# A second set of half-row buffers in the graph stage, and a longer pipeline without the unread product in the experts' stage

## The edit

The high and low halves of the hidden rows (ghh) get a second set, used by every other group; it takes the place of a stretch of memory that held raw graph weights earlier, so group 1 waits until those are used. In the experts' stage the product that nobody reads is left out of each segment (the 48 before the first segment stay), and the steps are staggered further: in step i TensorE transposes segment i-1, makes the first product of segment i-3 (before: i-2) and the second of i-5 (before: i-3). hsT and zsT have three buffers instead of two, yin twelve instead of nine. The first product's result alternates between two banks instead of three parts of one, and the transposes' between two banks instead of three. ScalarE normalises ahead of its copy of the weights, which is now of the segment before.

```diff
@@ -44,14 +44,13 @@
 EXP = 32
 EXP_PART = 4
 IDLE_SCATTER = 48
-IDLE_SEGMENT = 1
 EH = 64
 YROW = D + 4
 FSEGS = TILES + EXP - 1
 RIN = 6
 
 SEG_STEP = 6
-YIN = 9
+YIN = 12
 OUTS = 3
 LOADED_GAP = 9472
 EPS = 1e-5
@@ -119,7 +118,7 @@
         PK, PMQ, PG, PGL = PQ, PM, PS, PY
         PH = [PH0, PH1]
         SEG_BANK = [PK, PG]
-        ZS_BANK, O_BANK = [PT, PQ, PQT], [PH0, PH1, PY]
+        ZS_BANK, H_BANK, O_BANK = [PT, PQ], [PM, PS], [PH0, PH1, PY]
 
 
         res = sb("res", [P, TILES, YROW])
@@ -265,9 +264,9 @@
         ffirst_i = sb("ffirst_i", [1, FSEGS], I32, experts)
         yin = [sb(f"yin{i}", [P, YROW], F32, experts) for i in range(YIN)]
         zs = [sb(f"zs{i}", [P, D], F32, experts) for i in range(2)]
-        zsT = [sb(f"zsT{i}", [128, KC, P], F32, experts) for i in range(2)]
+        zsT = [sb(f"zsT{i}", [128, KC, P], F32, experts) for i in range(3)]
         w1s = [sb(f"w1s{i}", [128, KC, EH], F32, experts) for i in range(3)]
-        hsT = [sb(f"hsT{i}", [EH + 1, P], F32, experts) for i in range(2)]
+        hsT = [sb(f"hsT{i}", [EH + 1, P], F32, experts) for i in range(3)]
         orow = [sb(f"orow{i}", [P, D], F32, experts) for i in range(OUTS)]
         omiss = sb("omiss", [P, 1], F32, experts)
         oidx = [sb(f"oidx{i}", [P, 1], I32, experts) for i in range(OUTS)]
@@ -277,7 +276,9 @@
 
         loaded_place = sb("loaded_place", [128, LOADED_GAP // 4])
         fw2 = sb("fw2", [EH + 1, EXP * D])
-        raw_place = sb("raw_place", [128, 4 * GH + 16])
+
+        odd_place = [both(f"ghh_odd{i}", [128, 2, GT]) for i in range(2)]
+        raw_end = sb("raw_end", [128, 64])
         rb_b = sb("rb_b", [P, EXP])
         rwT = sb("rwT", [128, KC, EXP])
         fb1T = sb("fb1T", [EH, EXP])
@@ -299,7 +300,7 @@
         frank = sb("frank", [P, TILES])
         cT = both("cT", [128, 3, GT])
         ghid = [sb(f"ghid{i}", [128, 2, GT]) for i in range(2)]
-        ghh = [both(f"ghh{i}", [128, 2, GT]) for i in range(2)]
+        ghh = [[both(f"ghh{i}", [128, 2, GT]) for i in range(2)], odd_place]
         zt = sb("zt", [P, PAIR, D])
         zT = sb("zT", [128, KC, GT])
 
@@ -1018,9 +1019,12 @@
 
             def graph_hidden_high(g, c):
                 act.wait_ge(n_relu, 2 * g + c + 1)
-                if g:
-                    act.wait_ge(n_Y, 2 * (g - 1) + c + 1)
-                nc.scalar.copy(ghh[c][0][:, :, :], ghid[c][:, :, :]).then_inc(n_hhi, 1)
+                if g >= 2:
+                    act.wait_ge(n_Y, 2 * (g - 2) + c + 1)
+                elif g == 1:
+                    act.wait_ge(gw_lo, 2)
+                    act.wait_ge(gcol_pe, 1)
+                nc.scalar.copy(ghh[g % 2][c][0][:, :, :], ghid[c][:, :, :]).then_inc(n_hhi, 1)
 
             def route_input(g):
                 act.wait_ge(n_sh, g + 1)
@@ -1059,27 +1063,29 @@
                 if live(4):
                     route_input(i - 4)
 
-            act.wait_ge(f_bias, 2)
+            act.wait_ge(f_bias, 3)
             act.wait_ge(r_table, 2)
             act.wait_ge(f_w, 16 * (3 * (EXP // EXP_PART) + 1))
             experts_of = {}
-            for i in range(FSEGS + 2):
+            for i in range(FSEGS + 3):
                 if i < FSEGS:
-                    e = experts_of[i] = act.value_load(fkind_i[0:1, i:i + 1], min_val=0, max_val=EXP - 1)
-                    if i >= 3:
-                        act.wait_ge(f_h, i - 2)
-                    nc.scalar.copy(w1s[i % 3][:, :, :], fw1[:, :, bass.ds(e * EH, EH)]).then_inc(f_w1, 1)
                     act.wait_ge(F_IN[i % YIN], 16 * (i // YIN + 1))
                     if i >= 2:
                         act.wait_ge(f_T, i - 1)
                     y = yin[i % YIN]
                     ident_act(zs[i % 2][:, :], y[:, 0:D], scale=y[:, D:D + 1], bias=y[:, D + 1:D + 2]).then_inc(f_z, 1)
-                if i >= 2:
-                    n = i - 2
+                if 0 <= i - 1 < FSEGS:
+                    n = i - 1
+                    e = experts_of[n] = act.value_load(fkind_i[0:1, n:n + 1], min_val=0, max_val=EXP - 1)
+                    if n >= 3:
+                        act.wait_ge(f_h, n - 2)
+                    nc.scalar.copy(w1s[n % 3][:, :, :], fw1[:, :, bass.ds(e * EH, EH)]).then_inc(f_w1, 1)
+                if i >= 3:
+                    n = i - 3
                     act.wait_ge(f_h, n + 1)
-                    if n >= 2:
-                        act.wait_ge(f_o, n - 1)
-                    nc.scalar.activation(hsT[n % 2][0:EH, :], PM[0:EH, (n % 3) * P:(n % 3 + 1) * P], ACT.Relu,
+                    if n >= 3:
+                        act.wait_ge(f_o, n - 2)
+                    nc.scalar.activation(hsT[n % 3][0:EH, :], H_BANK[n % 2][0:EH, 0:P], ACT.Relu,
                                          bias=fb1T[:, bass.ds(experts_of[n], 1)]).then_inc(f_hTs, 1)
 
         @block_.vector
@@ -1651,7 +1657,7 @@
 
             def graph_hidden_low(g, c):
                 dve.wait_ge(n_hhi, 2 * g + c + 1)
-                nc.vector.tensor_tensor(ghh[c][1][:, :, :], ghid[c][:, :, :], f32(ghh[c][0][:, :, :]), ALU.subtract).then_inc(n_hlo, 1)
+                nc.vector.tensor_tensor(ghh[g % 2][c][1][:, :, :], ghid[c][:, :, :], f32(ghh[g % 2][c][0][:, :, :]), ALU.subtract).then_inc(n_hlo, 1)
 
             def graph_residual(g):
                 dve.wait_ge(n_x, g + 1)
@@ -1769,18 +1775,18 @@
             stepped()
             nc.vector.tensor_tensor(fpos_i[:, :], fpos[:, :], frank[:, :], ALU.add).then_inc(f_posi, 1)
             segment_tables(EXP, P, FSEGS, fkind, fkind_i, ffirst_i, 1, PS)
-            for i in range(2):
+            for i in range(3):
                 nc.vector.memset(hsT[i][EH:EH + 1, :], 1.0).then_inc(f_bias, 1)
 
-            for i in range(1, FSEGS + 3):
+            for i in range(1, FSEGS + 5):
                 if i - 1 < FSEGS:
                     n = i - 1
                     dve.wait_ge(f_T, n + 1)
-                    if n >= 2:
-                        dve.wait_ge(f_h, n - 1)
-                    nc.vector.tensor_copy(zsT[n % 2][:, :, :], chunks(ZS_BANK[n % 3], KC, P)).then_inc(f_zT, 1)
-                if i >= 3:
-                    n = i - 3
+                    if n >= 3:
+                        dve.wait_ge(f_h, n - 2)
+                    nc.vector.tensor_copy(zsT[n % 3][:, :, :], chunks(ZS_BANK[n % 2], KC, P)).then_inc(f_zT, 1)
+                if i >= 5:
+                    n = i - 5
                     y = yin[n % YIN]
                     dve.wait_ge(f_idx, 2 * n)
                     dve.wait_ge(F_IN[n % YIN], 16 * (n // YIN + 1))
@@ -2153,7 +2159,7 @@
                 pe.wait_ge(n_hlo, 2 * g + c + 1)
                 for m in range(2):
                     for j in range(PAIR):
-                        a = mm3(PY[0:P, j * D:(j + 1) * D], at(ghh[c], slice(None), m, slice(j * P, (j + 1) * P)),
+                        a = mm3(PY[0:P, j * D:(j + 1) * D], at(ghh[g % 2][c], slice(None), m, slice(j * P, (j + 1) * P)),
                                 at(g2, slice(None), 2 * c + m, slice(None)), c == 0 and m == 0 and j == 0, c == 1 and m == 1)
                 a.then_inc(n_Y, 1)
 
@@ -2208,45 +2214,43 @@
             mm(PS[:, 0:FSEGS], ones[0:EXP, :], cmp[0:EXP, 0:FSEGS], True, True).then_inc(sort_pe, 1)
 
             pe.wait_ge(f_w, 16 * (3 * (EXP // EXP_PART) + 1))
-            pe.wait_ge(f_bias, 2)
+            pe.wait_ge(f_bias, 3)
             pe.wait_ge(rw_ready, 2)
             pe.wait_ge(r_table, 2)
 
             def idle_product():
 
-                mm(PS[:, 256:256 + 128], ident[:, :], ones[:, :], True, True)
+                mm(PQT[:, 0:128], ident[:, :], ones[:, :], True, True)
 
             pe.wait_ge(f_ones, 3)
             for _ in range(IDLE_SCATTER):
                 idle_product()
             experts_of = {}
-            for i in range(1, FSEGS + 3):
-                if i >= 3:
-                    n = i - 3
+            for i in range(1, FSEGS + 5):
+                if i >= 5:
+                    n = i - 5
                     pe.wait_ge(f_hTs, n + 1)
                     if n >= 3:
                         pe.wait_ge(f_row, n - 2)
-                    mm(O_BANK[n % 3][0:P, 0:D], hsT[n % 2][:, :], fw2[:, bass.ds(experts_of[n] * D, D)], True, True).then_inc(f_o, 1)
-                if 0 <= i - 2 < FSEGS:
-                    n = i - 2
+                    mm(O_BANK[n % 3][0:P, 0:D], hsT[n % 3][:, :], fw2[:, bass.ds(experts_of[n] * D, D)], True, True).then_inc(f_o, 1)
+                if 0 <= i - 3 < FSEGS:
+                    n = i - 3
                     experts_of[n] = pe.value_load(fkind_i[0:1, n:n + 1], min_val=0, max_val=EXP - 1)
                     pe.wait_ge(f_w1, n + 1)
                     pe.wait_ge(f_zT, n + 1)
-                    if n >= 3:
-                        pe.wait_ge(f_hTs, n - 2)
+                    if n >= 2:
+                        pe.wait_ge(f_hTs, n - 1)
                     for k in range(KC):
```

(10 more changed lines are left out.)

## What the kernel has to compute

```python
# graph network, the node part
combined = concat([xn, edge_attr_agg, u_expanded], axis=1)
h = relu(combined @ W1 + b1)            # 512 hidden
y = h @ W2 + b2                         # 256 out

# expert layer: 32 experts, hidden 64, each token has one
xf = layernorm(x).reshape(-1, 256)
idx = argmax(xf @ router_w.T + router_b, axis=-1)
h = relu(einsum('nd,ndh->nh', xf, W1[idx]) + b1[idx])
out = relu(einsum('nh,nhd->nd', h, W2[idx]) + b2[idx])
return x + out
```

## Baseline

| | |
|---|---|
| time, median of 3 runs | 3181.98 us (3181.03 to 3182.66) |
| profiled execution | 3193.87 us, span 3191.5 us |
| TensorE matmul (PE) busy | 2777.9 us, 87% |
| VectorE (DVE) busy | 2111.4 us, 66% |
| GpSimd (POOL) busy | 1722.8 us, 54% |
| ScalarE (ACT) busy | 1523.6 us, 48% |
| granted TensorE clock, mean | 0.925 |

### One profiled run, no edit

The page is one execution under the profiler, slowest core; times in us unless marked ns, Lnnn a source line. Parts: engine busy times, 40 slices in busy tenths (PEclk is TensorE's granted clock), DMA queues, the critical chain, the costliest instruction groups (busy, mean ns, idle before and its releaser), DMA issues.

```text
span 3191.5 us, 56112 instructions
## 1 busy us (share of the span) xinstructions
PE 2777.9 (87%) x18838; PEld 2532.0 (79%) x18838; DVE 2111.4 (66%) x4835; ACT 1523.6 (48%) x2947; POOL 1722.8 (54%) x1611
## 2 busy tenths in 40 slices
PE   4888899999889999979999997888889878881798
PEld 2667789999788999978899996888888878881555
DVE  8887567777656777665666776888888855552243
ACT  0434366666355666535565653444444444440344
POOL 0011187777678888867888861455445521115444
PEclk7998899999999999989999998999999988885778
DMA  3001223232233322223223321333323221102332
GB/s 115 26 26 30 76 60 67 58 67 58 63 88 67 67 66 64 63 67 84 65 60 68 67 46 58 106 83 84 86 83 88 68 52 42 27 11 62 83 83 72
DMA packets 255488, 207.87 MB, mean 65 GB/s; under 512 B 165433, under 2 KB 194314, under 8 KB 255205
## 3 DMA queue, kind: packets, MB, share of 16 engines
q1 hardware_dynamic: 197606, 162.55, 19.0%
q0 software_dynamic: 57600, 41.75, 6.8%
HBM read 136.93 MB, written 70.16 MB: 65 GB/s over the span
## 4 chain that ended last, share of the span: by engine, by line
PE 22%; POOL 13%; issue 9%; DVE 7%; ACT 3%; DVEq 1%; DMA 0%; ACTq 0%; POOLq 0%; SPq 0%
PE bank L373 19%; POOL edges_sorted L723 9%; POOL tokens_sorted L788 2%; DVE xh L1259 1%; PE bank L1801 1%; DVE hidh_lo L1295 1%; POOL r L701 1%; PE bank L2246 1%; DVE oh L1487 1%; POOL ehl L740 1%; ACT ghid L1015 1%; DVE bn L1250 1%; ACT hidh_hi L835 1%; ACT ehl L911 1%; DVE res L1284 0%
## 5 line engine op out<-in xcount | busy, mean ns | idle before, releaser
L723 POOL DMA_INDIRECT edges_sorted<-staging,pos_i x850 | 1061.4, 1249 | 253.7 <-issue 231.1
L829 ACT ACTIVATE hid<-bank,b1p 128x250 f32<-128x250 f32 x800 | 331.9, 466 | 388.2 <-PE bank L373 386.0
L373 PE MATMUL bank<-h_hi,w_hi 128*128 128x250 f32 x1600 | 482.6, 302 | 19.8 <-DVE h_lo L1279 19.7
L1295 DVE TENSOR_TENSOR hidh_lo<-hid,hidh_hi 128x500 fp32r<-128x500 f32 x400 | 296.5, 741 | 272.9 <-ACT hidh_hi L835 265.1
L373 PE MATMUL bank<-w_hi,hidh_hi 128*125 128x256 f32 x1600 | 468.6, 293 | 0.0
L373 PE MATMUL bank<-w_hi,hidh_lo 128*125 128x256 f32 x1600 | 451.1, 282 | 0.0
L373 PE MATMUL bank<-h_hi,w_lo 128*128 128x250 f32 x1600 | 451.1, 282 | 0.0
L373 PE MATMUL bank<-w_lo,hidh_hi 128*125 128x256 f32 x1600 | 450.0, 281 | 0.0
L373 PE MATMUL bank<-h_lo,w_hi 128*128 128x250 f32 x1600 | 448.0, 280 | 0.0
L373 PE MATMUL bank<-wqk,h 128*125 128x256 f32 x1600 | 379.8, 392 | 0.6 <-ACT mbc L880 0.6
L373 PEld LDWEIGHTS bank<-wqk,h 128*125 128x125 f32 x1600 | 305.5, 195 | 46.9 <-issue 1.2
(11 more groups left out here) (281 smaller groups left out, 5856.0 us busy)
## 6 DMA issues: line engine op xcount, KB each, us to landing
staging<-edges_sorted SPq DMA_DIRECT2D x103, 260.0 KB, 2.7
staging<-in_edge_attr SPq DMA_DIRECT2D x50, 531.2 KB
queries<-qn SPq DMA_DIRECT2D x100, 250.0 KB
qin<-queries SPq DMA_DIRECT2D x100, 250.0 KB
edges_sorted<-staging,pos_i POOLq DMA_INDIRECT x850
rows_in<-edges_sorted SPq DMA_DIRECT2D x50, 260.0 KB, 2.7
yin<-tokens_sorted SPq DMA_DIRECT2D x81, 127.0 KB
raw<-in_L_mix_W SPq DMA_DIRECT2D x8, 1024.0 KB, 6.1
```

Of the source, the lines that this page charges most:

```text
L373: return nc.tensor.matmul(o, left, right, start=start, stop=stop, skip_group_check=True)
L723: nc.gpsimd.indirect_dma_start(out=edges_sorted, out_offset=bass.IndirectOffsetOnAxis(ap=pos_i[:, i:i + 1], axis=0), in_=stage[:, slot, j, ...
L829: a = nc.scalar.activation(hid[c % 2][:, j, :], chunks(PH[c % 2])[:, j, :], ACT.Gelu, bias=b1p[:, 2 * c + j:2 * c + j + 1])
L1295: nc.vector.tensor_tensor(hidh[c % 2][1][:, :, :], hid[c % 2][:, :, :], f32(hidh[c % 2][0][:, :, :]), ALU.subtract).then_inc(f_lo, 1)
```

## A guess before measuring

The prediction took TensorE to bound the graph stage and the experts' stage in the last 600 us. It summed 3182 - 50 - 25 - 36 + 2 = 3073 us, with a range of 3040 to 3112 us.

## On the chip

The edit saved 2.8% of the run time.

The kernel took 3090.56 us (median of 4 runs, 3088.85 to 3095.77) against 3182.03 us before: 91.5 us less, ratio 0.9716 with a 95% interval of 0.9699 to 0.9732. The profiled execution after took 3091.51 us, span 3089.8 us. The profiled execution before, 3193.87 us, lay 12 us above its median, so the two traces differ by 101.7 us where the medians differ by 91.5.

The account below looks back on a forecast made before the run.

Parts of the forecast that it names:

- The wait in the graph stage: Graph stage: a second buffer set lets ScalarE run ahead under the down-projection, TensorE running almost without a gap: -50 us.
- the forecast's way to the slower side: Experts' stage at lower clock, 25 us more; graph stage limited by VectorE's low halves, keeping 10 us: 3197 us; slower 0.02.
- The clock in the graph stage: Graph stage: TensorE's gaps go, so more runs at full clock; at most 30 us to be had, -25 us taken.
- The experts' stage: 81 segments: without the unread product and with two more steps in flight, 2.15 us per segment against 2.6: -36 us.
- 2 us back: Experts' stage: two more steps at the ends of the longer pipeline give back about 2 us.
- The unread product's 43.8 us: Experts' stage: the unread product's share of TensorE's 209.5 us for 77 segments; without it 165.7 us stay.
- The 209.5 us of TensorE's four kinds of product: Experts' stage: TensorE's four groups take 209.5 us for 77 segments in a 200 us stretch, so it is full.
- The experts' output buffers: Experts' stage: the three output buffers, which stay, may take some of the gain at full clock; no size given.

## Looking back

### Why the prediction was right in the total and wrong in two of its terms

Forecast were 3073 us and a range of 3040 to 3112; measured were 3090.6 us, 17.5 us above the forecast and inside the range. The gain of 91.5 us comes from the graph stage: with the second set of hidden-row buffers alone, and the experts' stage as before, the kernel took 3087.6 us against 3187.5 us of the kernel before in the same set of runs. That the total came inside the range owes something to luck: the graph stage gave more than forecast, the experts' stage next to nothing.

The wait in the graph stage, forecast at -50 us: right. ScalarE's rounding of a group's hidden rows waited for the down-projection of the group before, the next group's input stood behind it in ScalarE's and VectorE's order, and TensorE idled 2.2 us a group. With two sets TensorE's wait fell from 55.0 to 4.8 us. With one set of buffers and the gap filled by unread products the stage took 256.8 us from its first product to its last, and with the second set 205.3: 51.5 us for the wait by itself. VectorE did not become the limit, as the forecast's way to the slower side had it; it is 88% busy there and TensorE 100%.

The clock in the graph stage, forecast at -25 us: right in kind, too small. The granted clock went from 0.85 to 1.00. Filling the gap with useless products, and nothing else, brought the same 1.00 and took the stage from 296.0 to 256.8 us, 39 us. The forecast had bounded the term by 30 us, 0.12 of some 250 us of TensorE's work, from a stretch at 0.88, and then took less than its bound. The stage's mean was 0.85, and 0.15 of 250 us would have been 38 us, an estimate close to what was measured. On the rule of the Trainium skill, "TensorE: Matmul & The Clock Gate", Part 1, that the throttled state is the default and activity releases it, these traces agree: 0.85 with a gap in each group, 1.00 without.

The experts' stage, forecast at -36 us and 2 us back: wrong, and this is the step that failed. The forecast took 43.8 us of the unread product out of TensorE's time and left the other products at the durations of the trace before, which are an average of full and half clock. It thereby assumed that the mix of clocks would stay when the product went. It did not: the stage's clock was 0.51, where the trace before had 0.75, each product took about 25% longer, and for nearly all of the stage a segment took 2.49 us at half clock instead of the 2.15 us forecast. The cause is the missing product. In the old, shorter pipeline leaving it out took the clock from 0.87 to 0.50 and cost 39 us (3087.6 to 3126.4 us). With it put back in the whole change the clock was 0.87 and the kernel took 3068.7 us, against 3090.6 and 3094.5 us in two measurements without it. The longer pipeline by itself is worth about 19 us with the product in place (3087.6 to 3068.7 us); leaving the product out took that back.

The forecast had the low clock as a part of its way to the slower side, tied to a TensorE that idles for outputs and to a limit in VectorE, and gave 0.02 to a slower kernel. The low clock came in all eight executions of the whole change by their times, 3088.9 to 3095.8 us, and at half clock TensorE showed no idle time (20.00 us busy of every 20 from 2960 to 3060 us).

Two readings under that step were off as well. The unread product's 43.8 us are 212 records in a window of 200 us that begins at 2975 us, and the first segment begins at 2981: 56 of the records and 6.4 us belong to the unread products ahead of the segments, which stay, and the segments' own are 37.4 us. The 209.5 us of TensorE's four kinds of product in that window, read as a full engine, are sums of records that overlap. TensorE was busy for 181.8 us of the 200, and 2.6 us a segment, 200 us over 77, was too long: from the first output write to the last a segment took 2.49 us before and 2.41 us after.

The experts' output buffers, of which the forecast said that they may take some at full clock: so it was. With the product back and the clock at 0.87, VectorE waited 75.8 us for output writes and TensorE 10.6 us for VectorE's rows. But nine buffers instead of three did not keep the clock up reliably without the product. Three of four executions still took 3093 to 3099 us, and in the one of them that was profiled the clock fell after a gap of only 1.20 us; the fourth took 3031.8 us, and why is not shown.

In sum, of the 101.7 us between the two traces the graph stage and its routing gave 92.6 (75 forecast), 3.9 were there before that stage began, and 5.2 lie behind the scatter's start (34 forecast). Those 5.2 are not shown to be a gain. With the experts' stage as before, that stretch took 286.6 us with the second set of buffers and 290.6 us with the filled gap, and the whole change took 291.7 and 290.8 us; the 296.9 us of the trace before are of an execution 12 us above its median.

### What to carry to other kernels

Before removing work from TensorE, ask what its clock does without it: a cost per instruction read from a trace of mixed clocks holds only for that mix. An unread product can be worth more than it costs: here it takes 0.2 us of a segment at full clock and 0.4 us at half, and without it the kernel was 39 us longer over 81 segments. And filling a gap with unread products is a cheap way to measure how much of a stage's time is the clock's. Where an engine waits once per group on a buffer that is freed late, look past the waiter: the cost was 2.2 us on TensorE, two engines further on, and the repair a second buffer.

### What the runs showed of the hardware

The half clock can last with TensorE showing no gap. In the profiled execution of the whole change the granted clock stayed at 0.50, 1.2 GHz, from about 2906 us to the last product, with matmul records back to back. TensorE's window in that stretch:

```profile
2960.00:2980.00 20.00, 20.00 (x66) 12.10 (x64) 8.28 (x32) 10.07 (x24) 9.53 (x8) 0.50 0.32 82
```

In the kernel before, with one more product per segment, the clock fell too, at 3014 us after a gap of 1.19 us, but it rose again some 10 us later. Its timeline shows the transposes (L2246) go from the 0.68 us of half clock to 0.44, and the second products (fw,hsT) from 1.06 to 0.69:

```profile
3021.33 0.68 PE L2246 MATMUL bank<-ident,zs 125*128 125x125 f32 x2
...
3022.23 1.06 PE L373 MATMUL bank<-fw,hsT 65*125 x2
3023.22 1.09 PE L373 MATMUL bank<-zsT,w1s 128*64 128x125 f32 x4
3024.24 0.44 PE L2246 MATMUL bank<-ident,zs 125*128 125x125 f32 x2
3024.51 0.39 PE L373 MATMUL bank<-ones,ident 128*128 128x128 f32 x2
3024.95 0.69 PE L373 MATMUL bank<-fw,hsT 65*125 x2
```

The Trainium skill, "TensorE: Matmul & The Clock Gate", Part 1, has sustained busy time end the throttled state. By the busy column of the profile the measurement differs: 20.00 us of 20 at 0.50, over and over. So a stretch that the matmul records show as full, their ends being modelled, need not bring the full clock back; why it did not here these runs do not show.

Falling takes little. In the four profiled executions without the product the fall followed a gap of 3.12 us, one of 1.20 us, two of 0.91 and 0.79 us, and, right at the start of the segments, one of 1.06 us. In the first three cases the segments had held full clock for 15 us or more, so the full clock lasts that long without the product; once lost, it did not come back in any of the four.
